# Transposes of the score maxima moved to the end of their slot in two cross attentions

### Which function is being tuned?

```python
# layer 0: heads of 128, queries and keys RMS-normalised
q = rmsnorm((x @ Wq).reshape(B, Sq, H, D), gq)
k = rmsnorm((ctx @ Wk).reshape(B, Skv, H, D), gk)
v = (ctx @ Wv).reshape(B, Skv, H, D)
attn = softmax(einsum('bqhd,bkhd->bhqk', q, k) / sqrt(D))
x = x + einsum('bhqk,bkhd->bqhd', attn, v).reshape(B, Sq, H * D) @ Wo
...
# layer 1: heads of 16, layer-normalised queries and keys, 1,484 rows,
# and a second small attention over the last 16 rows
```

### What was edited?

In both cross attentions, TensorE's queue issues `maxima_T` behind the second half of the keys and the scores of its slot, instead of ahead of them. VectorE's `maxima`, which reduces its result, moves from the head of the slot to behind the score eviction and ahead of the running maximum.

```diff
@@ TensorE, cross_attention(X), slot
                     if X == 1 and tile_at(first, u, KEY + 2):
                         keys_1T(*tile_at(first, u, KEY + 2)[:2])
-                    if turn is not None:
-                        maxima_T(X, turn)
                     if spread is not None:
                         to_all_partitions(mcol, (pe_mb, X * B + spread))
...
                         scores(*score)
                     elif score:
                         scores_1(*score[:2])
+                    if turn is not None:
+                        maxima_T(X, turn)
                     if X == 1 and shared is not None:
                         sums_to_heads(shared)
@@ VectorE, cross_attention(X), slot
                     if key and X == 1:
                         key_sums(key[0], key[1])
-                    if turn is not None:
-                        maxima(X * B + turn)
                     if X == 0 and summed is not None:
                         reciprocal_sums(summed)
...
                         sum_probabilities(*value)
                     if X == 0 and score:
                         scores(*score)
+                    if turn is not None:
+                        maxima(X * B + turn)
+                    if X == 0 and score:
                         running_maximum(X, *score)
```

### What does the profiler show before the change?

The page is one execution under the profiler, slowest core; times in us unless marked ns, Lnnn a source line. Parts: engine busy times, 40 slices in busy tenths (PEclk is TensorE's granted clock), DMA queues, the critical chain, the costliest instruction groups (busy, mean ns, idle before and its releaser), DMA issues.

```text
span 2687.9 us, 54722 instructions
## 1 busy us (share of the span) xinstructions
PE 2465.0 (92%) x16858; PEld 1707.7 (64%) x16858; DVE 1986.1 (74%) x2978; ACT 1652.3 (61%) x4971; POOL 1785.6 (66%) x979
## 2 busy tenths in 40 slices
PE   6898999999999999999997888699999999999798
PEld 4566767777777777777764666455555555555555
DVE  4355898888888888888889356568787887877554
ACT  3334766667666666666763113278888888888411
POOL 1044788888888888888886212398888888888200
PEclk9699999999999999999999999699999999999899
DMA  4001000000000000000001200100000000000100
GB/s 144 0 32 35 13 24 18 24 24 19 24 19 24 19 24 18 24 24 18 18 10 41 73 8 1 31 21 19 16 19 19 17 19 16 19 19 2 74 4 11
DMA packets 51489, 66.12 MB, mean 25 GB/s; under 512 B 4852, under 2 KB 48312, under 8 KB 49720
## 3 DMA queue, kind: packets, MB, share of 16 engines
q1 hardware_dynamic: 51224, 62.79, 7.8%
HBM read 58.85 MB, written 3.93 MB: 23 GB/s over the span
## 4 chain that ended last, share of the span: by engine, by line
PE 72%; DVE 13%; issue 6%; ACT 6%; POOL 2%; DVEq 1%; DMA 0%; SPq 0%; ACTq 0%; POOLq 0%
PE PS L753 10%; PE PS L680 8%; PE PS L682 8%; PE PS L681 8%; PE PS L790 8%; PE PS L564 5%; PE PS L815 3%; PE PS L1129 3%; PE PS L769 3%; PE PS L744 2%; DVE big L1704 2%; PE PS L880 2%; PE PS L734 2%; DVE ssr L1664 2%; DVE big L1771 2%
## 5 line engine op out<-in xcount | busy, mean ns | idle before, releaser
L2202 POOL TENSOR_TENSOR rkr<-ssr,nhalf 125x16 f32<-125x16 f32 x192 | 640.1, 3345 | 123.6 <-DVE ssr L1755 121.9
L2185 POOL TENSOR_TENSOR rkr<-vek,nhalf 125x16 f32<-125x16 f32 x192 | 597.3, 3111 | 17.9 <-issue 2.0
L680 PE MATMUL PS<-w_hi,c_hi 128*125 128x512 f32 x960 | 491.5, 512 | 13.2 <-ACT c_hi L1312 5.0
L1664 DVE TENSOR_REDUCE ssr<-big 125x4 f32<-125x512 f32 x448 | 297.3, 681 | 175.9 <-ACT big L1264 172.8
L682 PE MATMUL PS<-w_hi,c_lo 128*125 128x512 f32 x960 | 380.8, 397 | 0.0
L681 PE MATMUL PS<-w_lo,c_hi 128*125 128x512 f32 x960 | 380.2, 396 | 0.0
L1270 ACT ACTIVATE xT<-PS 125x128 f32<-125x128 f32 x640 | 181.4, 283 | 250.2 <-PE PS L682 249.1
L1264 ACT ACTIVATE big<-PS 125x512 f32<-125x512 f32 x448 | 273.0, 615 | 95.8 <-DVE ssr L1664 94.5
L753 PE MATMUL PS<-big,keyT 128*125 (+3 forms) x768 | 324.8, 545 | 0.6 <-ACT big L1299 0.6
L1693 DVE TENSOR_TENSOR big<-big 125x896 f32<-125x896 f32 (+1 forms) x264 | 289.5, 1097 | 15.1 <-ACT big L1299 10.3
L1326 ACT ACTIVATE big<-big 125x896 f32<-125x896 f32 (+1 forms) x288 | 275.7, 958 | 17.9 <-DVE big L1771 13.9
(11 more groups left out here) (290 smaller groups left out, 5258.4 us busy)
## 6 DMA issues: line engine op xcount, KB each, us to landing
big<-in_ctxT_dram SPq DMA_DIRECT2D x128, 187.5 KB, 2.4
big<-in_ctx_dram SPq DMA_DIRECT2D x64, 187.5 KB
big<-in_w_dram SPq DMA_DIRECT2D x1, 2560.0 KB, 9.1
big<-in_wq_x_dram SPq DMA_DIRECT2D x1, 2048.0 KB, 8.2
big<-in_wo_x_dram SPq DMA_DIRECT2D x1, 2048.0 KB, 16.9
vo_out<-vo SPq DMA_DIRECT2D x1, 2048.0 KB, 6.3
vo<-vo_out SPq DMA_DIRECT2D x1, 2048.0 KB, 7.7
big<-in_factors_dram SPq DMA_DIRECT2D x1, 2048.0 KB, 8.7
```

The costliest lines, as they stand in the source:

```text
L680: pe.matmul(out, l_hi, r_hi, start=True, stop=False)
L1664: dve.tensor_reduce(ssr[0:CR, t % 2, 4 * n:4 * n + 4], sqr[0:CR, (sum(SUMS[:t]) + i) % 2, :].rearrange("p (h d) -> p h d", h=4), AX.X, ALU ...
L2185: pool.tensor_tensor(rkr[0:CR, t % 6, :], vek[0:CR, t % 2, :], nhalf[0:CR, 0:H], ALU.pow)\
L2202: pool.tensor_tensor(rkr[0:n_rows, t % 6, :], ssr[0:n_rows, t % 2, :], nhalf[0:n_rows, 0:H], ALU.pow)\
```

### How fast was the old version?

| what | value |
|---|---|
| median of 3 runs | 2686.92 us (2686.19 to 2689.51) |
| profiled execution, own time | 2689.84 us |
| its span in the trace | 2687.9 us |
| busy over the span: TensorE, VectorE, GpSimd, ScalarE | 92%, 74%, 66%, 61% |
| stretch 300 to 1250 us (first cross attention): TensorE, VectorE, GpSimd, ScalarE busy | 912.67, 808.15, 798.84, 650.42 us of 950 |
| stretch 1850 to 2510 us (second cross attention), in the same order | 617.35, 518.97, 546.88, 556.35 us of 660 |
| granted TensorE clock in the two stretches | 1.00 and 0.99 |

### Did it help?

New time over old: 0.9971, so close to no change.

The changed kernel takes 2682.24 us (median of 15 runs, 2670.66 to 2691.86) against 2689.83 us for the kernel before on the same chip (15 runs, 2683.67 to 2696.29). The ratio is 0.9971, 95% interval 0.9958 to 0.9983: faster by 0.17 to 0.42%. The profiled execution of the changed kernel took 2675.82 us, its span is 2673.9 us.

A forecast was written before the change was run, and what follows sets the result against it. TensorE was taken to bound both cross attentions. The first was to win 6 to 7 us, the second zero: 2686.9 - 6.4 = 2680.5 us, range 2672 to 2690; faster 0.5, same 0.36, slower 0.14.

The forecast's parts named there:

- all of it into the first cross attention: First cross attention: TensorE's transposes wait for VectorE's last running maximum, 23.0 us in 13 waits; 6 to 7 us won there.
- only about 0.45 would be won: First cross attention, turn slot: scores then wait for the queries' low part until about 837.04, ending at 838.97 instead of 839.43.
- The term: First cross attention: about 0.45 us won per batch, over 14 to 16 batches 6 to 7 us.
- counted as zero: Second cross attention: transposes change places with scores, VectorE's reductions wait one score block later, both engines end as before; zero.
- without a gap: Both cross attentions: TensorE bounds them and runs nearly without a gap in every slot; what it waits for can be won.
- The way to a slower time: VectorE's two maxima reductions, 1.14 us, come late for the next slot's spread: 18 us lost, 2699 us; slower 0.14.
- the half keys to be free to start at once: First cross attention, turn slot: the second half of the keys, 1.46 us of TensorE, fills the wait after the change.

### Why was the prediction right, and what it left out?

The main cause of the outcome: in the first cross attention TensorE sat idle some 1.7 us per batch for the last running maximum ahead of the 7 transposes. The change puts the second half of the keys (1.46 us) into that wait, and a wait for the low part of the new batch's queries, hidden until then, limits the gain to 0.41 us in the turn slot and 0.34 us per batch: over 14 batches at full clock 1047.9 instead of 1052.7 us. In the second cross attention the change costs 3.2 us over 14 batches (667.35 instead of 664.12). The medians differ by 7.6 us of 2690, more than these lengths give; where the rest lies is not shown, and outside these stretches the granted clock differs from execution to execution.

- **Where the time is won.** The prediction put all of it into the first cross attention. With the change there alone the kernel took 0.9964 of the time before; in the second alone 1.0011, with an interval that includes 1. The 14 batches of the first stage took 1048.1 us with the change there alone, and 1052.5 with the change in the second alone.
- **How much.** It said that of 1.77 us (an average with one wait of 3.0 us in it) only about 0.45 would be won, since the scores would then wait for the low part of the queries, which VectorE computes right behind the maximum. The trace shows that wait, 0.97 us in the slot looked at, and 0.41 us won. The mechanism was right to a few hundredths of a microsecond. The term was too large by the next slot, whose first keys now follow the transposes: 0.34 us per batch stay, 4.8 us in 14 batches and some 5.4 in 16 (an estimate, 16 times 0.34), not 6 to 7. That the stage as a whole came out 6.5 us shorter, inside the forecast, is in part luck: 1.6 us of it lie outside the 14 batches, and with the change in the first stage alone that part was 182.7 us, as before the change. The time was forecast as 2680.5 us from a kernel before of 2686.9, and is 2682.24 beside one of 2689.83.
- **That this wait is the limit**, and not another engine, is shown by taking it away in two ways. With the low part of the queries computed ahead of the running maximum the turn slot lost another 1.13 us, the 14 batches 9.3 us, and the kernel took 0.9939 of the time before; with the transposes moved between the keys and the scores, where they fill the wait, the slot lost 0.67 us, the 14 batches 9.6 us, and the kernel took 0.9956.
- **The second cross attention** was counted as zero because the transposes only change places with the scores and both engines would end the slot about when they did. That step missed: 14 batches take 667.4 us or more in each of four kernels with the new order there, and 664.1 in each of two with the old one. VectorE's wait for the transposes grew from 0.93 to 1.47 us in a turn slot, so it normalised the next keys later and TensorE, which transposes them, had nothing left to spare; from the keys' transposes to the spread it took 4.68 instead of 4.53 us. At one place, between the third spread and the fourth, the clock fell behind a wait of 1.39 us in the four kernels and not in the two, about 1.7 us more. Why it fell there stays open, and so does whether the late keys make all of the 0.12 us of the other steps. Nor does TensorE run without a gap in this stage, as the prediction had it: its largest wait from 1850 to 2510 us is for these normalised keys, 35.2 us in 30 waits before the change.
- **The way to a slower time** was that the reductions of the maxima, now behind the score eviction on VectorE, would come too late for their spread in the next slot. In the first cross attention of the changed kernel they end at 832.07 us and the spread starts at 832.48 with no wait: 0.4 us to spare. The mechanism is real, only not reached: with the low part of the queries moved ahead they ended behind that point, and the next slot grew from 7.14 to 7.59 us. What did cost time lies in the second stage, the late keys and the fall of the clock.
- **What it left out.** It took the half keys to be free to start at once. They are held until 824.89 us by ScalarE's squares of the first half, whose bank they use, which left TensorE's weight loads idle for 0.82 us. It cost nothing only because the wait for the queries ended later. It also could not see that the stretch ahead of the change differs by several us from one execution to the next.

### What carries over to other kernels?

When work is moved into a wait, ask what the work behind it waits for: the gain is the distance to the next semaphore to arrive, not the length of the wait that is filled. Here both were produced by one in-order VectorE queue, about 1 us apart (their ends lie 1.00 us apart in the slot shown before the change), and the transposes did better in the gap between the two than at the end of the slot. A stage that is counted as zero wants its own run too: by the length of the second stage, 724.0 us with the change in the first alone and 726.3 with it in both, it had better stayed as it was there. When a change is worth 0.3%, compare the length of its own stage in the two traces, since code that it never touched may differ by as much, and of that stage the batches at full clock.

### What did the runs show of the hardware?

The start of the first cross attention lies at 243.5 us in the trace before and at 231.1 to 245.6 us in those of the five other kernels, although the code ahead of it is the same in all of them. The granted TensorE clock in that stretch goes along with it: before, the changed kernel, and the kernel with the change in the first cross attention alone (starts at 243.5, 236.3 and 231.1 us), 40 to 160 us (us of PE, PEld, DVE, ACT and POOL busy, then the clock, DMA share, GB/s):

```profile
40.00:160.00 120.00, 106.71 (x673) 70.66 (x671) 52.98 (x99) 44.22 (x90) 14.92 (x30) 0.80 0.04 18
```

```profile
40.00:160.00 120.00, 106.70 (x729) 73.39 (x728) 58.36 (x109) 46.74 (x95) 17.66 (x36) 0.87 0.04 18
```

```profile
40.00:160.00 120.00, 104.68 (x760) 72.49 (x759) 62.07 (x115) 48.71 (x99) 20.50 (x40) 0.94 0.04 18
```

The clock was granted at 0.80, 0.87 and 0.94 of full speed in the same code. This goes with 12 us of difference between executions, and the stretch ahead makes 7.2 of the 14.0 us between the two profiled spans; whether the changed stage has any part in it is not shown, and nothing in its code reaches back there. Whole runs go the same way: of the 15 of the changed kernel the shortest, 2670.66 us, has the highest mean clock, 0.977, and the longest, 2691.86 us, one of 0.968.

Nor does one wait decide the clock. In the second cross attention it fell behind a wait of 1.39 us in four kernels and stayed at 1.00 behind the same wait in two. In the first, with the transposes between keys and scores, it fell to the lower level, 1.2 instead of 2.4 GHz (granted 0.50 from 1386 to 1388 us), after an idle of 1.96 us; the first matmul of the next half keys then took 1.31 us and a later one 0.63. The kernel before idled 2.01 us at the matching place of the last batch and kept its speed, with 0.75 and 0.40 us.

The Trainium skill, page "TensorE: Matmul & The Clock Gate", Part 1, says that a hardware block sets the gate "based on how busy the PE has been recently", with half and full rate as its two levels. The durations above, 1.31 against 0.75 us for one matmul and 0.63 against 0.40 for another, agree with two levels; which history of use makes the difference between these places, the runs do not settle.
